# Mixture-of-experts block with a token mixer: the expert logits with the turned norm as stationary operand, and new orders on three engines

## The edit

The gate product is turned around. The turned norm (128 channels by 128 tokens) is now the stationary operand and the gate's 8 columns move, so the logits of a block come out with tokens on partitions. Per block there are 8 such products where 2 products and 4 transposes stood. All 8 blocks write side by side into one bank, and ScalarE copies them out once at the end. The buffer lgt and two semaphores go. The orders of the steps of TensorE, VectorE and ScalarE are written anew, at the start and in the loop. Below, the diff cut to its core: the order at the start of each engine, and TensorE's in the loop.

```diff
-        lgt_at = here()
...
-        lgt = tensor_at("lgt", [E, BT], F32, lgt_at)
...
-        a_tp, a_xt, a_gt, a_lc, a_tr, a_lg = (Signal(n) for n in ("a_tp", "a_xt", "a_gt", "a_lc", "a_tr", "a_lg"))
+        a_tp, a_xt, a_gt, a_lg = (Signal(n) for n in ("a_tp", "a_xt", "a_gt", "a_lg"))
...
-            def gate_out(g):
-                act.wait_ge(*a_gt.at(g + 1))
-                need(act, a_tr, g)
-                act.activation(lgt[:], ps[0:E, 6, :], ACT.Copy).then_inc(*a_lc.one)
-
-            def logits(g):
-                act.wait_ge(*a_tr.at(g + 1))
-                act.activation(logit[:, g * BJ:(g + 1) * BJ, :],
-                               ps[:, 7, 0:BJ * E].rearrange("p (a b) -> p a b", a=BJ), ACT.Copy).then_inc(*a_lg.one)
+            def logits():
+                act.wait_ge(*a_gt.at(NB))
+                act.activation(logit[:, :, :].rearrange("p a b -> p (a b)"), ps[:, 6, 0:NJ * E], ACT.Copy).then_inc(*a_lg.one)
 
...
             weights_high(0)
             turned(0, ht, 0, LG1, LB1)
             norm_turned(0)
-            gate_out(0)
             high_k(0)
+            weights_high(1)
+            norm_turned(1)
             high_v(0)
-            weights_high(1)
+            norm_turned(2)
+            high_r(0)
             deltas(0)
-            norm_turned(1)
-            high_r(0)
             weightings(0)
...
-                    dve.wait_ge(*a_lg.at(NB))
+                    dve.wait_ge(*a_lg.at(1))
...
             norm_spread(0)
             norm_spread(1)
+            constants()
             norm_out(0)
-            constants()
             norm_out(1)
             norm_spread(2)
+            norm_spread(3)
+            shift_one(0)
+            mix_k(0)
+            mix_v(0)
+            low(MK, 0, flo[0], fhi[0])
+            norm_out(2)
+            mix_r(0)
             weights_low(0)
-            shift_one(0)
-            mix_v(0)
-            mix_k(0)
-            norm_out(2)
-            low(MK, 0, flo[0], fhi[0])
-            norm_spread(3)
+            norm_out(3)
             low(MV, 0, flo[1], fhi[1])
-            mix_r(0)
             weights_low(1)
             low(MR, 0, flo[0], fhi[0])
-            norm_out(3)
+            norm_spread(4)
             weighted(0)
-            norm_spread(4)
+            norm_out(4)
             received(0)
...
             def norm_gate(g):
                 if g == 0:
-                    pe.wait_ge(*const_ok.at(N_CONST))
                     pe.wait_ge(*const_ld.at(2))
                 pe.wait_ge(*a_xt.at(g + 1))
-                need(pe, a_lc, g)
-                for c in range(HC):
-                    last = pe.matmul(ps[0:E, 6, :], gw[:, c, :], gt[g % 2][:, c, :], start=(c == 0), stop=(c == HC - 1))
+                for j in range(BJ):
+                    n = g * BJ + j
+                    for c in range(HC):
+                        last = pe.matmul(ps[:, 6, n * E:(n + 1) * E], gt[g % 2][:, c, j * P:(j + 1) * P], gw[:, c, :],
+                                         start=(c == 0), stop=(c == HC - 1))
                 last.then_inc(*a_gt.one)
-
-            def norm_back(g):
-                pe.wait_ge(*a_lc.at(g + 1))
-                need(pe, a_lg, g)
-                for j in range(BJ):
-                    last = pe.transpose(ps[:, 7, j * E:(j + 1) * E], lgt[0:E, j * P:(j + 1) * P], id32[0:E, 0:E])
-                last.then_inc(*a_tr.one)
 
...
-                    pe.wait_ge(*a_lg.at(NB))
+                    pe.wait_ge(*a_lg.at(1))
...
+            first_turn(0)
             norm_turn(0)
-            first_turn(0)
             norm_turn(1)
             norm_gate(0)
+            norm_gate(1)
+            norm_turn(2)
             key_product(0)
             value_product(0)
-            norm_back(0)
-            norm_gate(1)
-            norm_turn(2)
             receptance_product(0)
             norm_gate(2)
-            norm_back(1)
             norm_turn(3)
             out_product(0)
+            first_turn(1)
+            norm_turn(4)
             norm_gate(3)
-            norm_turn(4)
-            norm_back(2)
-            first_turn(1)
-            norm_back(3)
             norm_turn(5)
             norm_gate(4)
             second_turn(0)
+            norm_gate(5)
             norm_turn(6)
             key_product(1)
-            norm_gate(5)
-            norm_back(4)
+            norm_gate(6)
             value_product(1)
-            norm_gate(6)
             norm_turn(7)
-            norm_back(5)
             receptance_product(1)
-            norm_back(6)
             norm_gate(7)
-            norm_back(7)
             out_product(1)
             gate_product(0)
             first_turn(2)
             keys(0, 0)
+            expert_sums(0)
             keys(0, 1)
-            expert_sums(0)
             values(0, 0)
             keys(0, 2)
+            keys(0, 3)
+            keys(0, 4)
+            keys(0, 5)
+            values(0, 1)
             second_turn(1)
-            values(0, 1)
-            keys(0, 3)
...
                     keys(c, 0)
                     keys(c, 1)
                     keys(c, 2)
-                if there(c):
+                    values(c, 0)
                     keys(c, 3)
-                    values(c, 0)
-                if p == 3:
-                    route_counts()
                 if there(e):
                     expert_sums(e)
                 if there(c):
+                    keys(c, 4)
+                if p == 3:
+                    route_counts()
+                if there(c):
                     values(c, 1)
-                    values(c, 2)
-                    keys(c, 4)
+                    keys(c, 5)
                 if there(a):
                     second_turn(a)
                 if there(c):
-                    keys(c, 5)
+                    keys(c, 6)
                 if there(n):
                     key_product(n)
+                if there(c):
+                    values(c, 2)
+                    values(c, 3)
+                    keys(c, 7)
+                    values(c, 4)
+                if there(n):
                     value_product(n)
-                if there(c):
-                    keys(c, 6)
-                    keys(c, 7)
-                    values(c, 3)
-                if there(n):
                     receptance_product(n)
                 if there(c):
-                    values(c, 4)
                     values(c, 5)
                     values(c, 6)
                     values(c, 7)
```

More of the change, by code:

```diff
@@ L732, in x_act, with first_high @@
                 act.activation(xs[i % XR][:, 0:H], xg[i % GR][:], ACT.Copy, scale=XS).then_inc(*e_xhi.one)
+            def first_high():
+                for i in range(XR):
+                    x_act(i)
             def expert_high(e, k):
@@ L743, in _ @@
             norm_turned(0)
-            gate_out(0)
             high_k(0)
+            weights_high(1)
+            norm_turned(1)
             high_v(0)
-            weights_high(1)
+            norm_turned(2)
+            high_r(0)
             deltas(0)
-            norm_turned(1)
-            high_r(0)
             weightings(0)
-            gate_out(1)
             first_norm(1)
-            norm_turned(2)
-            logits(0)
             receptance(0)
             norm_turned(3)
-            logits(1)
@@ L759, in _ @@
-            gate_out(2)
+            turned(0, ht, 1, LG1, LB1)
             norm_turned(4)
-            logits(2)
-            gate_out(3)
-            turned(0, ht, 1, LG1, LB1)
             second_norm(0)
-            logits(3)
             norm_turned(5)
             high_k(1)
+            high_v(1)
+            norm_turned(6)
             turned(1, h2t, 0, LG2, LB2)
-            gate_out(4)
-            norm_turned(6)
-            high_v(1)
             high_r(1)
             deltas(1)
-            gate_out(5)
@@ L775, in _ @@
             weightings(1)
-            logits(4)
             norm_turned(7)
-            gate_out(6)
-            logits(5)
             receptance(1)
             high_cr(0)
-            logits(6)
-            gate_out(7)
+            logits()
             expert_squares(0)
-            logits(7)
+            high_ck(0)
             first_norm(2)
-            high_ck(0)
             gates(0)
+            zero_slots()
+            turned(0, ht, 2, LG1, LB1)
             key(0, 0)
-            turned(0, ht, 2, LG1, LB1)
@@ L791, in _ @@
             key(0, 1)
             second_norm(1)
+            key(0, 2)
+            route_exp(0)
+            key(0, 3)
+            key(0, 4)
             high_k(2)
-            key(0, 2)
+            turned(1, h2t, 1, LG2, LB2)
+            key(0, 5)
+            expert_high(0, 0)
             high_v(2)
-            expert_high(0, 0)
+            key(0, 6)
+            expert_high(0, 1)
             high_r(2)
-            key(0, 3)
-            turned(1, h2t, 1, LG2, LB2)
             deltas(2)
-            key(0, 4)
@@ L802, in _ @@
[L802 to L805, removed]
```

(180 more changed lines are left out.)

## The computation

```python
xn = layernorm(x)
# part 1, per token, with a shift by one token inside each sequence
h = layernorm(xn) * g1 + b1;  hh = time_shift(h)
k, v, r = (h * m + hh * (1 - m)) @ W.T          # three products, 256 x 256
x1 = xn + sigmoid(r) * wkv(k, v) @ Wo.T
h = layernorm(x1) * g2 + b2;  hh = time_shift(h)
kk = (h * cm_mk + hh * (1 - cm_mk)) @ Wkey.T    # 256 -> 1024
part1 = x1 + sigmoid((h * cm_mr + hh * (1 - cm_mr)) @ Wcr.T) * (silu(kk) @ Wval.T)
# part 2, top 2 of 8 experts
logits = xn @ gate_w.T                          # 4096 x 8
multiplier, top2 = routing(logits)
part2 = sum over e of w_e * ((silu(xn @ w1[e].T) * (xn @ w3[e].T)) @ w2[e].T)
out = x + part1 + part2
```

## Baseline

| what | before |
|---|---|
| time, median of 3 (lowest to highest) | 710.09 us (709.11 to 712.04) |
| the profiled execution: its time, its span | 711.2 us, 709.4 us |
| TensorE busy | 665.9 us, 94% |
| VectorE busy | 432.6 us, 61% |
| ScalarE busy | 391.5 us, 55% |
| GpSimd busy | 308.8 us, 44% |
| share of the chain that ended last | TensorE 77%, VectorE 7%, DMA 6%, ScalarE 5% |

### Its profile

How to read it: one execution, slowest core, us unless ns; L and a number is a source line. 1 busy time by engine, 2 the same in 40 slices (tenths; PEclk the granted TensorE clock), 3 DMA queues, 4 the chain that set the end, 5 groups by cost and what they waited for, 6 DMA issues and landing times.

```text
span 709.4 us, 11553 instructions
## 1 busy us (share of the span) xinstructions
PE 665.9 (94%) x3274; PEld 422.7 (60%) x3275; DVE 432.6 (61%) x763; ACT 391.5 (55%) x617; POOL 308.8 (44%) x293
## 2 busy tenths in 40 slices
PE   2899999999999999999999999899999999999992
PEld 1455676667767676676666545455556565555562
DVE  6899698786878858857485354344444444444530
ACT  3556865875748757386453244445545454554541
POOL 6442000000006877673321016556666667666643
PEclk9999999999999999999999999999999999999996
DMA  9633104215051250524249998999999999999974
GB/s 317 239 120 110 70 32 158 82 49 219 2 207 60 81 189 2 207 61 182 56 93 336 419 224 143 141 159 168 159 162 169 156 166 167 161 168 146 187 118 59
DMA packets 155866, 105.36 MB, mean 149 GB/s; under 512 B 119504, under 2 KB 148432, under 8 KB 154544
## 3 DMA queue, kind: packets, MB, share of 16 engines
q1 hardware_dynamic: 139856, 86.03, 45.4%
q0 software_dynamic: 15680, 18.69, 18.4%
q10 hardware_dynamic: 288, 0.15, 0.1%
HBM read 47.93 MB, written 28.97 MB: 108 GB/s over the span
## 4 chain that ended last, share of the span: by engine, by line
PE 77%; DVE 7%; DMA 6%; ACT 5%; issue 3%; POOL 1%; POOLq 0%; ACTq 0%; DVEq 0%
PE ps L1689 22%; PE ps L1462 21%; PE ps L1551 12%; PE ps L1700 11%; DMA out<-yb,slot_to 5%; PE ps L1510 4%; PE ps L1424 2%; PE ps L1440 2%; PE ps L1561 1%; PE ps L1530 1%; DVE flo L1092 1%; POOL out L552 1%; DVE ew L1222 1%; ACT ht L648 1%; ACT squares L724 1%
## 5 line engine op out<-in xcount | busy, mean ns | idle before, releaser
L1689 PE MATMUL ps<-ew,xt 128*128 x852 | 195.1, 379 | 0.0
L552 POOL DMA_INDIRECT out<-yb,slot_to x71 | 112.7, 1587 | 135.4 <-DMA out<-yb,slot_to 78.0
L1689 PEld LDWEIGHTS ps<-ew,xt 128*128 128x128 f16 x852 | 83.3, 98 | 86.4 <-issue 0.8
L1399 DVE SCALAR_TENSOR_TENSOR hh<-ps,gsc,sa 128x512 f32<-128x512 f32 x71 | 53.3, 750 | 130.0 <-ACT sa L875 126.2
L1551 PE MATMUL ps<-sk,wval 128*128 128x512 f32 x256 | 114.9, 592 | 0.0
L1700 PE MATMUL ps<-ew,htr 128*128 x852 | 106.0, 274 | 9.2 <-issue 6.2
L875 ACT ACTIVATE sa<-ps,unx 128x512 f32<-128x512 f32 x71 | 48.8, 687 | 115.9 <-PE ps L1689 115.8
L1700 PEld LDWEIGHTS ps<-ew,htr 128*128 128x128 f16 x852 | 79.9, 98 | 43.0 <-issue 27.9
L507 POOL DMA_INDIRECT slot_scratch<-pay,slot x64 | 78.5, 1227 | 23.7 <-issue 19.5
L537 POOL DMA_INDIRECT xg<-xn_scratch,slot_from x71 | 73.6, 1037 | 34.0 <-DVE xs L1254 22.6
L1551 PEld LDWEIGHTS ps<-sk,wval 128*128 128x128 f32 x256 | 47.7, 190 | 49.1 <-issue 46.0
(11 more groups left out here) (186 smaller groups left out, 961.7 us busy)
## 6 DMA issues: line engine op xcount, KB each, us to landing
stage<-wexp_in SPq DMA_DIRECT2D x8, 1536.0 KB, 9.8
ew_scratch<-ew SPq DMA_DIRECT2D x14, 768.0 KB, 6.1
ew<-ew_scratch SPq DMA_DIRECT2D x14, 768.0 KB, 13.2
x<-x_in SPq DMA_DIRECT2D x8, 512.0 KB, 6.5
xx<-x_in SPq DMA_DIRECT2D x8, 512.0 KB, 4.4
out<-xx SPq DMA_DIRECT2D x8, 512.0 KB, 3.0
xn_scratch<-xq SPq DMA_DIRECT2D x6, 512.0 KB, 3.1
xn<-xn_scratch SPq DMA_DIRECT2D x6, 512.0 KB, 4.3
```

Of the source, the lines that this page charges most:

```text
L552: pool.indirect_dma_start(out=out, out_offset=rows_of(slot_to, i), in_=yb[i % YR][:], in_offset=None, compute_op=ALU.add).then_inc(*e_add[ ...
L1399: dve.scalar_tensor_tensor(hh[i % 2][:], ps[:, UP[i % 2][1], :], gsc[:, i:i + 1], sa[i % 2][:], ALU.mult, ALU.mult).then_inc(*e_h.one)
L1689: last = pe.matmul(ps[:, bank, :], xt[v % XR][:, t, :], ew[:, bass.ds(off + (part + w + c * F), F)], start=(c == 0 and n == 0), stop=(c == ...
```

## Expected

TensorE was taken to bound the kernel, VectorE close behind. Gate saving -5.7, wait for copied logits -1.0 and +1.1 us gave -5.6 us: 704.5 us, between 699.5 and 710.

## On the chip

The kernel now needs 1.2% more time.

The changed kernel takes 719.05 us (median of 4, 717.37 to 720.43), the kernel before 711.07 us in the same comparison. The ratio is 1.0117, with a 95% interval of 1.0089 to 1.0145: 1.2% slower, where 0.8% faster was forecast.

The account below looks back on a forecast made before the run.

Parts of the forecast that it names:

- their new orders I take as neutral: Later steps: they lose a little ScalarE load, and their new orders change nothing, since TensorE has little idle time to win.
- the 1.0 us of waits for the copied logits: TensorE's wait for the logits that ScalarE copied: goes with the 16 copies, 1.0 us off.
- The gate's cost: New gate on TensorE: 128 records at 103 to 138 ns, 13.2 to 17.7 us, likely 13.7.
- The mechanism, load and not columns: New gate's products on TensorE: each record costs its 128x128 float32 weight load, not its 8 moving columns.
- the forecast saving of 5.7 us: TensorE's work at the gate: 19.4 us of wide products and turning back removed, new gate added, 5.7 us off.
- The first key product's delay: At the start, behind the second block's gate and third block's turn: 1 to 2 us later, partly paid back.
- The other side: Strongest way to slower: float32 loads of 190 ns and more, gate 24 us, 2 us waits: 716 us; slower 0.10.

## Review

### Why the prediction was wrong

The forecast was 704.5 us (699.5 to 710); measured were 719.05.

**Main cause.** The new orders of the start, together with the narrow gate, cost 11.8 us. With the old start put back, and nothing else, the kernel takes 705.14 us (ratio to the kernel before 0.9948) instead of 719.05 (1.0117). TensorE reaches its first turn (transpose) of the gated block, early in the loop's first pass, at 123.10 instead of 134.91 us. Of these 11.8 us, 6.5 are longer busy time of TensorE and 5.2 more idle time. Two parts of the loss are measured by themselves. Most is TensorE's clock: with 128 moving columns in each gate product instead of 8, in the same orders and nearly the same gate time (1.95 for 1.85 us), the first gated turn comes at 127.69 us, 7.2 us earlier, and the kernel, which leaves the logits out, takes 711.11 us (ratio 1.0021). With the old form of the gate product (8 stationary columns, 512 moving ones) in the new orders it is much the same, 128.06 us and a ratio of 1.0011. Up to 2.4 of these 7.2 us may be in part chance, as the profile with 128 columns shows the clock at full already ahead of the first gate, where the two kernels do the same. The other part is a wait: with the routing's pick put behind the third block's mixes on VectorE, and its exponential later on ScalarE, the turn comes 3.0 us earlier and the kernel takes 714.28 us (ratio 1.0076). The two can't be added to the last tenth, since TensorE's wait for ScalarE at 97 us also had a fall of the clock behind it. The rest of the late start, 1.6 us if they are added all the same, was not taken apart.

**The step that failed: "their new orders I take as neutral".** They were not, in either direction. The loop's orders alone gain 3 us (last gated turn at 405.00 for 407.97 us, and 706.73 us in all for 709.56). The start's lose. The prediction argued that TensorE has little idle time to win there and did not ask what idle time new orders can make: in the changed kernel TensorE waits 2.5 us at 55 us for the second norm and 3.1 us near 100 us for ScalarE, waits which the kernel before doesn't have. Up to the first gated turn its idle time rose from 19.0 to 24.3 us, although the 1.0 us of waits for the copied logits went as forecast.

**The step that was missing: the clock.** The forecast priced the gate by its time on TensorE and never by what it does to the work behind it. The granted clock over 41 to 66 us fell from 1.00 to 0.73, and work that nobody touched grew: output products 14.2 for 11.0 us, transposes 15.1 for 12.9 us up to the first gated turn. Even with the gate changed alone the clock fell twice (0.72 over 50 to 56 and over 70 to 76 us), and the 3.0 us that the gate saved shrank to 0.4 us at that turn. The Trainium skill, "TensorE: Matmul & The Clock Gate", section "What's actually happening", says that the array's clock is passed or halved by how busy the engine has been lately. The trace agrees in that the falls in the gate's stretch stand next to idle time (1.21 and 2.53 us). But busy time in the profile's rows was not enough here: records that look busy (1.85 us without a gap) did not keep the clock up with 8 moving columns and did with 128.

**The gate's cost.** Forecast were 13.2 to 17.7 us for all eight gates, likely 13.7, from 103 to 138 ns a record. At full clock a record takes 1.85 / 16 = 116 ns, inside the range, so 14.8 us would be the sum. The mechanism, load and not columns, was right at full clock. But three of the eight ran at half clock (3.42 and 3.58 us ahead of the first rise of the clock, into which the second gate was moved, and 3.42 us at 59 us), and the sum became 19.7 us, against 19.4 us removed: the forecast saving of 5.7 us was none. The Trainium skill, "TensorE: Matmul & The Clock Gate", section "LDWEIGHTS (loading the stationary operand)", gives the columns of the load divided by 1.2 as nanoseconds; the estimate for 128 columns is 107 ns, near the 116.

**The first key product's delay.** Forecast were 1 to 2 us; it began at 28.53 instead of 25.19 us, 3.3 us late. The two gates and two turns ahead of it ran at half clock.

**The other side.** The way named to a slower kernel was a gate of 24 us from loads of 190 ns and more, with new waits of 2 us. The loads did not come (116 ns at full clock), the waits did. So the time came near its 716 us mostly for another reason.

### What to carry to other kernels

Turning a product around so that it moves few columns saved little of TensorE's time here, where the load for each product sets its length (16.4 for 19.4 us with the gate alone changed), and it cost more in clock than it saved once the new orders put waits next to it. Where such products are needed, look for waits near them, and read the granted clock and the durations of untouched groups behind them before believing the saving. New orders are best tried stage by stage: here the loop's gained 3 us and the start's lost 12, and taken together they hid each other.

### What the runs showed of the hardware

- The clock of TensorE fell although the engine was idle only briefly: with 8 moving columns in the gate and a short wait (1.21 us) it went to half (output product 5.17 us), with 128 moving columns and nearly the same wait (1.16 us) it did not (3.72 us).
- Sixteen times the moving columns cost 0.10 us a gate, 1.95 for 1.85 us: with a 128x128 float32 load for each product, the columns up to 128 were nearly free.
- Wide products with only 8 stationary columns (512 moving ones, 1.88 us a gate) kept the clock as the 128-column ones did: 0.93 over 41 to 66 us in both kernels.
